# A cross-attention and FFN block on one core: 32 small matmuls in front, and the first loads dealt out anew over two DMA queues

## The chip, the cores and the metric

The kernel runs on one core of a Trainium2 chip. The metric is the device time of one execution in microseconds (us). Engines are named as in the profile: PE (TensorE matmul; PEld is its weight load), DVE (VectorE), ACT (ScalarE), POOL (GpSimd), SP (SyncE, which issues DMAs here). ACT issues DMAs too; `SPq` and `ACTq` are the issuing instructions of the two.

## The reference

`x` and `ctx_2048` are float32, 64 x 64 x 256. The reference is a cross-attention and then a gated FFN, each on a layer norm, each added to its input:

```python
x = x + _L0_xattn_ref(_layernorm(x), ctx_2048, Wq, Wkv, Wout, bout)   # 8 heads of 64; Wq 512x64, Wkv 1024x64, Wout 64x512
x = x + _L0_ffn_ref(_layernorm(x), gate_w, up_w, down_w, gate_s, up_s, down_s)   # 704 inner rows, scales per row

q = einsum('oc,bcn->bon', Wq, x); k, v = split(einsum('oc,bcm->bom', Wkv, context))
sim = einsum('bhdi,bhdj->bhij', q, k); attn = softmax(sim)
out = einsum('oc,bcn->bon', Wout, einsum('bhij,bhdj->bhid', attn, v)) + bout
g = (x @ gate_w.T) * gate_s;  u = (x @ up_w.T) * up_s;  y = ((silu(g) * u) @ down_w.T) * down_s
```

## The kernel before

The 64 batches run as 32 pairs. A pair puts two batches on the 128 partitions; its two batches are called `a` and `b`. All float32 values are carried as a float16 and a float16 rest (`_hi`, `_lo`), and a product is three float16 matmuls.

The order of the work is written out by hand. Each engine has three scripts: `..._BEFORE` (the fill), `..._ORDER` (the loop body, run for two pairs at a time) and `..._AFTER`. An item such as `k:b.0` is the step `k`, batch `b`, pair 0. `walk` goes through a script and calls the function that the item's name stands for; each engine works strictly in its own order, and semaphores hold an instruction until what it reads is there.

The steps at the start that matter here, with the lines of the profile:

- **Loads.** SP: `load_qk` (L629, L631: Wq, and the K half of Wkv twice), `load_x` (L587), `load_vo` (L634, L636: Wout, and the V half of Wkv twice), `load_c` (L591, the context), `load_pair` (L595). ACT: `load_gu` (L573 to L577: gate and up weights of the FFN, their last 64 rows, and their scales). A DMA adds 16 to a semaphore when it has landed; `ld_a` is that of `load_qk`, `ld_b` of `load_vo`, `ld_f` of all eight FFN loads.
- **Weights of the attention.** On PE `set_a` (L663, eight float32 matmuls, Wk^T Wq), `set_t` (L671, Wout transposed), `set_b` (L678). ACT copies the result of `set_t` out (`wout_t`); DVE splits those of `set_a` and `set_b` into two float16 parts (`split_a`, `split_b`: L983 and L985).
- **FFN weights.** DVE multiplies them by their scales (`scale_gu`: L1000 to L1006, 14 instructions) when `ld_f` is full. In DVE's order this stands between `split_a` and `split_b`, and ahead of everything of the attention.
- **First pair.** DVE, POOL and ACT normalise x (`stats` L1067, `mean`, `eps`, `rstd` L1220 on POOL, `nmr` L1079, `xn` L924 on ACT). ACT rounds x and the context to float16 (`x_hi`, `c_hi`), POOL forms the rests (`x_lo` L1208, `c_lo` L1215), SP moves all four into `xc` (`move.0`, L606 and L607).
- **Then** PE computes keys (`k:b.0`, L761 and L755), ACT rounds them (`k_hi`), DVE forms the rest (`k_lo:b.0`, L1056), and PE computes scores for the row maxima (`mx`, L720), which DVE reduces (`max`, L1028). SP moves the keys into `km`, and with those `s:3a.0` can begin (L708, L709).

The front of the five scripts:

```python
ACT_BEFORE: load_gu.0 xn.0 xn.1 x_hi.0 c_hi.0 x_hi.1 wout_t.0 c_hi.1 ones:0.0 ones:1.0 k_hi:b.0 k_hi:a.0 ...
DVE_BEFORE: ones:3.0 ones:2.0 stats.0 mean.0 stats.1 eps.0 mean.1 eps.1 nmr.0 nmr.1 split_a.0 scale_gu.0
            stats.2 mean.2 eps.2 split_b.0 nmr.2 k_lo:b.0 max:3b.0 max:2b.0 k_lo:a.0 ...
POOL_BEFORE: rstd.0 rstd.1 c_lo.0 x_lo.0 x_lo.1 c_lo.1 rstd.2 ...
PE_BEFORE:  set_a.0/n6 set_t.0/n2 set_b.0/n2 k:b.0/f3 k:a.0/f0 mx:1b.0/w12 ...
```

Of the kernel before, what the change touches and what calls it, by code (L numbers as in the profile page):

```python
# [13 lines left out]
SC = 16.0  # L14
BODY = 4
FIRST_FULL = 6

def orders(text):

# [25 lines left out]
def banks_of(where):  # L45

    if where[0] == "n":
# [51 lines left out]
    xt.6/n0 down.5/n1 s:0a.8/w2 s:2b.8/w1 gu:1.6/n0 mx:1a.9/w23  # L99
""")  # L100
ACT_BEFORE = script("""
    load_gu.0 xn.0 xn.1 x_hi.0 c_hi.0 x_hi.1 wout_t.0 c_hi.1 ones:0.0 ones:1.0 k_hi:b.0 k_hi:a.0 c_hi.2 xn.2
    ffn_hi:3.0 max_row:b.0 g_hi:b.0 x_hi.2 ffn_hi:0.0 max_row:a.0 c_hi.3 k_hi:b.1 exp:3a.0 exp:2a.0 k_hi:a.1
    p_hi:2a.0 exp:3b.0 g_hi:a.0 p_hi:3a.0 exp:1a.0 exp:1b.0 exp:0b.0 p_hi:1b.0 exp:0a.0 p_hi:0b.0 g_hi:b.1
    exp:2b.0 p_hi:3b.0 max_row:b.1 ffn_hi:4.0 p_hi:0a.0 p_hi:1a.0 ffn_hi:1.0 p_hi:2b.0 max_row:a.1 k_hi:b.2
# [62 lines left out]
    sum:2b.7 p_lo:1a.8 p_lo:0a.8 p_lo:2b.8  # L168
""")
SP_BEFORE = script("""  # L170
    load_qk.0 load_x.0 load_x.1 load_vo.0 load_c.0 load_pair.0 load_x.2 load_x.3 load_c.1 move.0 load_c.2 move.1
    move_lo:b.0 move_hi:a.0 load_x.4 load_c.3 load_down.0 move_hi:b.0 move_lo:a.0 move_hi:a.1 move_lo:b.1
    move_hi:b.1 move.2 move_lo:a.1 load_x.5 load_c.4 move_hi:a.2 move_hi:b.2 move_lo:a.2 load_pair.1 move.3
    load_pair.2 move_lo:b.2 move_lo:b.3 load_c.5 move_hi:b.3 load_x.6 move_lo:a.3 load_x.7 move_hi:a.3 load_c.6
# [60 lines left out]
ALL_ORDERS = (PE_ORDER, ACT_ORDER, DVE_ORDER, POOL_ORDER, SP_ORDER)  # L235
ALL_BEFORE = (PE_BEFORE, ACT_BEFORE, DVE_BEFORE, POOL_BEFORE, SP_BEFORE)
ALL_AFTER = (PE_AFTER, ACT_AFTER, DVE_AFTER, POOL_AFTER, SP_AFTER)
SETUP = {"load_qk", "load_vo", "load_down", "load_gu", "set_a", "set_t", "set_b", "ffn", "wout_t", "ffn_hi", "ones",
         "split_a", "split_b", "scale_gu", "scale_d", "ffn_lo"}


# [24 lines left out]
def xattn_ffn(nc, x, ctx_in, wq, wkv, wout, bout, gate_w, up_w, down_w, gate_s, up_s, down_s, out):  # L266
    NB, C, N = x.shape
    HID = wq.shape[0]
    D = 64
# [16 lines left out]
    with ExitStack() as stack:  # L286
# [3 lines left out]
        def sem(name):  # L290
            return stack.enter_context(nc.semaphore(name))

        ident = sb("ident", [P, P])
# [22 lines left out]
        xn = sb("xn", [P, 2, N])  # L316
# [37 lines left out]
        wk2, wv2 = raw(H, 2, D), raw(H, 2, D)  # L354
        wq_sb, wout_sb, woutT = raw(H, D), raw(HC), raw(HC)
# [11 lines left out]
        h_hi, h_lo = view(FT + 1, P, dt=F16), view(FT, P, dt=F16)  # L367
# [15 lines left out]
        def bank(n):  # L383
            return duo[n // 2][:, n % 2 * 512:n % 2 * 512 + 512]

        ld_a, ld_b, ld_f = sem("ld_a"), sem("ld_b"), sem("ld_f")
        ld_x = [sem(f"ld_x{i}") for i in range(2)]
        ld_c = [sem(f"ld_c{i}") for i in range(2)]
        mv_x = [sem(f"mv_x{i}") for i in range(4)]
# [181 lines left out]
        def load_gate_or_up(eng, n):  # L571
            w_ap, dst, s_ap, col = ((gate_w, gate_raw, gate_s, gs_col), (up_w, up_raw, up_s, us_col))[n]
            eng.dma_start(dst[:, 0:FT, :], w_ap[0:FT * P].rearrange("(k p) n -> p k n", p=P)).then_inc(ld_f, 16)  # L573
            eng.dma_start(tail_raw[n * TAIL:(n + 1) * TAIL, :], w_ap[FT * P:INTER]).then_inc(ld_f, 16)
            eng.dma_start(col[:, 0:FT], s_ap[0:FT * P].rearrange("(k p) -> p k", p=P),
                         allow_slow_non_contiguous=True).then_inc(ld_f, 16)
            eng.dma_start(ts_col[n * TAIL:(n + 1) * TAIL, :],  # L577
                         s_ap[FT * P:INTER].rearrange("(p a) -> p a", a=1)).then_inc(ld_f, 16)

        @block.sync  # L580
        def _(sp):
            def rows(src, pr):
                return src[bass.ds(pr.g * BODY + 2 * pr.off, 2)].rearrange("b c n -> (b c) n")

            def load_x(pr, k):
                wait(sp, done["xn"], count("xn", pr.back(2)))
                sp.dma_start(x_in[:, pr.off % 2, :], rows(x, pr)).then_inc(ld_x[pr.off % 2], 16)  # L587

            def load_c(pr, k):
                wait(sp, done["c_lo"], count("c_lo", pr.back(2)))  # L590
                sp.dma_start(c_in[:, pr.off % 2, :], rows(ctx_in, pr)).then_inc(ld_c[pr.off % 2], 16)  # L591

            def load_pair(pr, k):
                wait(sp, done["x2"], count("x2", pr.back(2)))
                sp.dma_start(x_pair[:, pr.off % 2, :], rows(x, pr)).then_inc(ld_p[pr.off % 2], 16)  # L595

            def store(pr, k):
                sp.wait_ge(done["finish"], count("finish", pr))
                sp.dma_start(rows(out, pr), y_out[:, pr.off % 2, :]).then_inc(st_y[pr.off % 2], 16)

            def move_pair(pr, k):
                sp.wait_ge(done["c_lo"], count("c_lo", pr))
                sp.wait_ge(done["x_lo"], count("x_lo", pr))
                for odd, e in enumerate(batches_of(pr)):
                    slot, own = e.off % 4, stage[odd * D:(odd + 1) * D, pr.off % 2]
                    sp.dma_start(xc[0:D, slot], own).then_inc(mv_x[slot], 16)  # L606
                    sp.dma_start(xc[D:P, slot, 1:4:2, :], own[:, 1:3, :]).then_inc(mv_x[slot], 16)  # L607

            def move_hi(e, k):
                slot = e.off % 4  # L610
                sp.wait_ge(done["k_hi"], count("k_hi", e))
                for odd in range(2):
                    src = kk_hi[odd * D:(odd + 1) * D, slot].rearrange("d j n -> d (j n)")
                    sp.dma_start(km[0:D, slot, odd], src.unsqueeze(1).to_broadcast([D, 2, H // 2 * N])).then_inc(mv_k[slot], 16)

            def move_lo(e, k):
                slot = e.off % 4
                sp.wait_ge(done["k_lo"], count("k_lo", e))
                for odd in range(2):
                    src = kk_lo[odd * D:(odd + 1) * D, e.off % 2].rearrange("d j n -> d (j n)")  # L620
                    sp.dma_start(km[D:P, slot, odd, 0], src).then_inc(mv_k[slot], 16)

            does = {"load_x": load_x, "load_c": load_c, "load_pair": load_pair, "store": store, "move": move_pair,
                    "move_hi": move_hi, "move_lo": move_lo}

            kv = wkv.rearrange("(s h d) c -> s d h c", s=2, d=D)

            def load_qk(e, k):
                sp.dma_start(wq_sb, wq.rearrange("(h d) c -> d h c", d=D)).then_inc(ld_a, 16)  # L629
                for c in range(2):  # L630
                    sp.dma_start(wk2[:, :, c, :], kv[0]).then_inc(ld_a, 16)  # L631

            def load_vo(e, k):
                sp.dma_start(wout_sb, wout).then_inc(ld_b, 16)  # L634
                for c in range(2):
                    sp.dma_start(wv2[:, :, c, :], kv[1]).then_inc(ld_b, 16)  # L636

            def load_down(e, k):
                down = down_w.rearrange("(k p) i -> p k i", p=P)
                sp.dma_start(down_raw[:, :, 0:INTER], down).then_inc(ld_d, 16)  # L640
                sp.dma_start(down_raw[:, :, INTER:INTER + TAIL], down[:, :, FT * P:INTER]).then_inc(ld_d, 16)
                sp.dma_start(ds_col[:], down_s.rearrange("(k p) -> p k", p=P),
                             allow_slow_non_contiguous=True).then_inc(ld_d, 16)
                for n in range(2):
                    sp.dma_start(bout_col[n * D:(n + 1) * D, :], bout.rearrange("(p a) -> p a", a=1)).then_inc(ld_d, 16)

            does.update({"load_qk": load_qk, "load_vo": load_vo, "load_down": load_down})

            def turn(e, item, at, nxt_e, nxt):
                does[item[0]](e, item[1])  # L650

            walk(sp, 4, turn)
            for slot in range(2):
                sp.wait_ge(st_y[slot], NPAIR // 2 * 16)

        @block.tensor
        def _(pe):
            mm = nc.tensor.matmul
# [6 lines left out]
                last.then_inc(set_done["set_a"], 1)  # L665

            def set_t(e, k, where):
                pe.wait_ge(ld_b, 3 * 16)
                pe.wait_ge(const_done, 1)
                for h in range(H):  # L670
                    last = nc.tensor.transpose(tile_at(where)[0:D, h * D:(h + 1) * D], wout_sb[:, h * D:(h + 1) * D],  # L671
                                               ident[0:D, 0:D])
                last.then_inc(set_done["set_t"], 1)

            def set_b(e, k, where):
                pe.wait_ge(set_done["wout_t"], 1)
                for h in range(H):
                    last = mm(tile_at(where)[:, h * D:(h + 1) * D], wv2[:, h].rearrange("d a c -> d (a c)"),  # L678
                              woutT[:, h * D:(h + 1) * D], start=True, stop=True)
                last.then_inc(set_done["set_b"], 1)  # L680
# [162 lines left out]
            def turn(e, item, at, nxt_e, nxt):  # L843
                bank_free(pe, e, at)
                does[item[0]](e, item[1], item[4])

            pe.wait_ge(memset_done, 2)
            walk(pe, 0, turn)

        @block.scalar  # L850
        def _(act):
# [6 lines left out]
                    last = copy(km[D:D + H, slot, odd, 1].rearrange("p (j n) -> p j n", n=N), diag)  # L858
                return last

            def load_gu(e, k):
                load_gate_or_up(act, 0)
                load_gate_or_up(act, 1)

            def wout_t(e, k):
                act.wait_ge(set_done["set_t"], 1)
# [82 lines left out]
            def h_round(pr, r):  # L949
# [5 lines left out]
                else:  # L955
# [3 lines left out]

            does = {"exp": exps, "p_hi": p_round, "k_hi": k_round, "g_hi": g_round, "max_row": max_row_copy,  # L960
                    "c_hi": c_round, "xn": ln_apply, "x_hi": x_round, "xn2": ln2_apply, "xt_hi": xt_round,
                    "tanh": tanh, "h_hi": h_round, "load_gu": load_gu, "wout_t": wout_t, "ones": ones, "ffn_hi": ffn_hi}

            def turn(e, item, at, nxt_e, nxt):
                does[item[0]](e, item[1])
# [293 lines left out]
```

## Time before, and its profile

| what | us |
|---|---|
| time, median of 3 runs | 945.95 (945.73 to 946.46) |
| time of the profiled execution | 950.58 |
| its span, first to last instruction | 948.8 |
| PE busy | 851.5 |
| DVE, ACT, POOL busy | 753.5, 759.1, 765.9 |
| first matmul | 8.22 |
| first matmul of the first pair (`k:b.0`) | 19.53 |

The profile shows one execution, which took 4.63 us more than the median of the others (950.58 - 945.95). Times in the trace count from the first instruction, so a step at 19.53 stands 19.53 us into the span of 948.8.

### The profile page before, as it was taken

Reading aid. Unit: us, or ns where it says so; the run is one execution under the profiler, and the core shown is the slowest. Engines: PE = TensorE matmul, PEld = TensorE weight load, DVE = VectorE, ACT = ScalarE, POOL = GpSimd, SP = SyncE. Lnnn points to the kernel's source line nnn. Section 1 sums busy time; section 2 is a strip of 40 time slices with the busy share of each in tenths; the row PEclk is TensorE's granted clock in tenths of the full one; section 3 lists DMA queues with packets and bytes.
Section 4 is the critical chain, followed back from the end, with each engine's and each line's share of the span. In section 5 each row is a group of like instructions: output and inputs, shape, how many; then the busy total and the mean of one; then the engine's idle time right before and its main releaser. Section 6 shows DMA issues by size and latency. Waiting matters only on the chain.

```text
span 948.8 us, 32482 instructions
## 1 busy us (share of the span) xinstructions
PE 851.5 (90%) x12458; PEld 669.3 (71%) x12458; DVE 753.5 (79%) x1279; ACT 759.1 (80%) x1036; POOL 765.9 (81%) x586
## 2 busy tenths in 40 slices
PE   5778999999999797997979979799797997999996
PEld 3346777777777685776767767577675776787785
DVE  6888988888988587786878858778597786888855
ACT  4579999998899598796978959779597795998882
POOL 3179998988999689696996969959699696999992
PEclk9989999999999899998989979899799998999999
DMA  7524434333433144331443414433144331443300
GB/s 172 143 59 111 107 93 118 96 85 85 113 100 99 48 107 108 78 90 49 107 108 79 107 31 107 108 79 102 35 107 108 79 99 39 107 107 85 96 8 18
DMA packets 68223, 84.94 MB, mean 90 GB/s; under 512 B 13104, under 2 KB 39088, under 8 KB 68080
## 3 DMA queue, kind: packets, MB, share of 16 engines
q1 hardware_dynamic: 65136, 81.30, 34.2%
q8 instruction: 125, 2.05, 0.9%
q10 hardware_dynamic: 2944, 1.45, 0.6%
q14 instruction: 18, 0.15, 0.0%
HBM read 15.60 MB, written 4.19 MB: 21 GB/s over the span
## 4 chain that ended last, share of the span: by engine, by line
PE 60%; issue 11%; DVE 10%; POOL 7%; ACT 6%; DMA 3%; SPq 2%; DVEq 0%; ACTq 0%; POOLq 0%
PE duo L708 9%; PE duo L825 9%; PE duo L709 9%; PE duo L836 6%; PE duo L720 5%; POOL p_lo L1185 5%; PE duo L738 4%; PE duo L740 4%; PE duo L739 4%; DVE nmax L1028 3%; PE duo L784 3%; ACT p_f L883 2%; PE duo L761 2%; PE duo L778 2%; ACT kk_hi L853 1%
## 5 line engine op out<-in xcount | busy, mean ns | idle before, releaser
L1185 POOL TENSOR_TENSOR p_lo<-p_f,p_hi 128x1024 f16<-128x1024 f32 x256 | 542.4, 2135 | 74.3 <-ACT p_hi L853 74.3
L1028 DVE TENSOR_REDUCE nmax<-duo 128x4 f16<-128x1024 f32 x256 | 308.0, 1220 | 53.6 <-PE duo L720 52.5
L883 ACT ACTIVATE p_f<-duo 128x1024 f32<-128x1024 f32 x256 | 252.1, 1029 | 23.6 <-PE duo L709 13.9
L853 ACT ACTIVATE p_hi<-p_f 128x1024 f16<-128x1024 f32 x256 | 265.1, 1059 | 0.6
L708 PE MATMUL duo<-xc,km 128*128 128x256 f16 x1024 | 239.2, 275 | 4.2 <-DMA km<-kk_lo 1.0
L709 PE MATMUL duo<-xc,km 72*128 72x256 f16 x1024 | 238.7, 274 | 0.0
L738 PE MATMUL duo<-g_hi,p_hi 128*128 128x65 f16 x2048 | 199.0, 195 | 1.4 <-POOL p_lo L1185 1.0
L739 PE MATMUL duo<-g_lo,p_hi 128*128 128x64 f16 x2048 | 198.8, 193 | 0.0
L740 PE MATMUL duo<-g_hi,p_lo 128*128 128x65 f16 x2048 | 198.6, 194 | 0.0
L738 PEld LDWEIGHTS duo<-g_hi,p_hi 128*128 128x128 f16 x2048 | 187.3, 98 | 4.0 <-issue 1.4
L739 PEld LDWEIGHTS duo<-g_lo,p_hi 128*128 128x128 f16 x2048 | 186.9, 99 | 0.8
L740 PEld LDWEIGHTS duo<-g_hi,p_lo 128*128 128x128 f16 x2048 | 186.9, 97 | 0.0
L825 PE MATMUL duo<-xt_hi,gu_hi 128*128 128x128 f16 x704 | 138.5, 235 | 31.2 <-issue 28.6
L825 PE MATMUL duo<-xt_lo,gu_hi 128*128 128x128 f16 x704 | 138.0, 235 | 22.1 <-issue 22.1
L1200 POOL TENSOR_TENSOR heads<-heads 128x512 f32<-128x512 f32 (+1 forms) x128 | 127.8, 1000 | 33.4 <-DVE heads L1044 30.7
L825 PE MATMUL duo<-xt_hi,gu_lo 128*128 128x128 f16 x704 | 138.2, 235 | 0.0
L708 PEld LDWEIGHTS duo<-xc,km 128*128 128x128 f16 x1024 | 100.6, 98 | 49.5 <-ACT p_f L883 14.4
L709 PEld LDWEIGHTS duo<-xc,km 72*128 72x128 f16 x1024 | 100.7, 98 | 16.0 <-issue 0.3
L1114 DVE SCALAR_TENSOR_TENSOR late<-late,duo 128x256 f32<-128x256 f32 x64 | 35.3, 552 | 93.1 <-ACT late L946 92.6
L825 PEld LDWEIGHTS duo<-xt_hi,gu_hi 128*128 128x128 f16 x704 | 74.7, 106 | 43.3 <-issue 37.0
L946 ACT ACTIVATE late<-duo 128x256 f32<-128x256 f32 x64 | 31.2, 487 | 80.8 <-PE duo L825 80.7
L720 PE MATMUL duo<-kk_hi,xc 64*128 64x512 f16 x512 | 79.5, 389 | 15.1 <-DVE nmax L1028 7.0
(94 smaller groups left out, 1462.1 us busy)
## 6 DMA issues: line engine op xcount, KB each, us to landing
km<-kk_hi SPq DMA_DIRECT2D x128, 256.0 KB, 3.9
km<-kk_lo SPq DMA_DIRECT2D x128, 128.0 KB, 2.5
xc<-stage SPq DMA_DIRECT2D x64, 128.0 KB, 2.4
x_in<-in_x_dram SPq DMA_DIRECT2D x32, 128.0 KB, 2.2
c_in<-in_ctx_dram SPq DMA_DIRECT2D x32, 128.0 KB, 3.0
x_pair<-in_x_dram SPq DMA_DIRECT2D x32, 128.0 KB, 2.2
xc<-stage SPq DMA_DIRECT2D x64, 64.0 KB, 2.1
out_dram<-late SPq DMA_DIRECT2D x32, 128.0 KB, 2.4
```

What stands on the lines that cost most here:

```text
L708: mm(o, km[:, slot, h % 2, 0, at:at + P], xc[:, slot, 1, :], start=True, stop=False)
L709: last = mm(o, km[0:D + H, slot, h % 2, 1, at:at + P], xc[0:D + H, slot, 0, :], start=False, stop=True)
L720: last = mm(duo[int(where[1 + odd])][:, hp * 512:(hp + 1) * 512], xc[part, slot, 1, it * P:(it + 1) * P], kk_hi[part, slot, 2 * hp:2 * hp ...
L738: mm(o, ph, gh, start=jt == 0, stop=False)
L739: mm(o[:, 0:D], ph, gl, start=False, stop=False)
L740: last = mm(o, pl, gh, start=False, stop=jt == IT - 1)
L825: last = mm(o, a[:, j, w, :], b[:, j, :], start=n == 0, stop=n == len(passes) - 1)
L853: return nc.scalar.activation(o, i, ACT.Copy)
L883: nc.scalar.activation(p_f[:, e.off % 2, u].rearrange("p h n -> p (h n)"), in_bank("s", e, u), ACT.Exp).then_inc(done["exp"], 1)
L1028: V.tensor_reduce(nmax[:, e.off % 2, it, 4 * odd:4 * odd + 4], in_bank("mx", e, it, odd).rearrange("p (h n) -> p h n", n=N), AX_X, ALU.max ...
L1185: G.tensor_tensor(row(p_lo[:, e.off % 2, u]), row(p_f[:, e.off % 2, u]), row(p_hi[:, e.off % 2, u]), ALU.subtract).then_inc(done["p_lo"], 1)
L1200: G.tensor_tensor(o, a, b, ALU.add).then_inc(done["sum"], 1)
```

## The change

PE issues 32 float32 matmuls of the identity by its own first 32 columns before anything else, as soon as POOL has built the identity (`const_done`). Nothing reads their result. The first loads change their queue and their order: the K and V weights and Wout go out on ACT, ahead of the gate weights; SP keeps Wq, and behind it come x, both contexts and the up weights. `set_t` now waits for Wout alone, and the wait for the V weights stands in front of `set_b`.

```diff
@@ -102 (ACT) and -171 (SP) @@
 ACT_BEFORE = script("""
-    load_gu.0 xn.0 xn.1 x_hi.0 c_hi.0 x_hi.1 wout_t.0 c_hi.1 ...
+    load_kvo.0 load_gate.0 xn.0 xn.1 x_hi.0 c_hi.0 x_hi.1 wout_t.0 c_hi.1 ...
 SP_BEFORE = script("""
-    load_qk.0 load_x.0 load_x.1 load_vo.0 load_c.0 load_pair.0 load_x.2 load_x.3 load_c.1 move.0 load_c.2 move.1
+    load_q.0 load_x.0 load_x.1 load_c.0 load_c.1 load_up.0 load_pair.0 load_x.2 load_x.3 move.0 load_c.2 move.1
...
-            def load_qk(e, k):
+            def load_q(e, k):
                 sp.dma_start(wq_sb, wq.rearrange("(h d) c -> d h c", d=D)).then_inc(ld_a, 16)
...
+            def load_up(e, k):
+                load_gate_or_up(sp, 1)
...
             def set_t(e, k, where):
-                pe.wait_ge(ld_b, 3 * 16)
+                pe.wait_ge(ld_o, 16)
...
             def set_b(e, k, where):
                 pe.wait_ge(set_done["wout_t"], 1)
+                pe.wait_ge(ld_b, 2 * 16)
...
+            pe.wait_ge(const_done, 1)
+            for _ in range(WARM):
+                mm(bank(0)[:, 0:WARM_N], ident[:], ident[:, 0:WARM_N], start=True, stop=True)
             pe.wait_ge(memset_done, 2)
             walk(pe, 0, turn)
...
+            def load_kvo(e, k):
+                for c in range(2):
+                    act.dma_start(wk2[:, :, c, :], kv[0]).then_inc(ld_a, 16)
+                act.dma_start(wout_sb, wout).then_inc(ld_o, 16)
+                for c in range(2):
+                    act.dma_start(wv2[:, :, c, :], kv[1]).then_inc(ld_b, 16)
+
+            def load_gate(e, k):
                 load_gate_or_up(act, 0)
-                load_gate_or_up(act, 1)
```

`WARM` and `WARM_N` are both 32. Line numbers differ a little between the two programs.

ACT's program, its start, before (`late` holds the raw FFN weights, `p_f` the raw attention weights):

```order
L573 DMA late<-in_L_ffn_gate_w_dram 128x5x256
L574 DMA late<-in_L_ffn_gate_w_dram 64x256
L575 DMA gs_col<-in_L_ffn_gate_s_dram 128x5x1
L577 DMA ts_col<-in_L_ffn_gate_s_dram 64x1
L573 DMA late<-in_L_ffn_up_w_dram 128x5x256
L574 DMA late<-in_L_ffn_up_w_dram 64x256
L575 DMA us_col<-in_L_ffn_up_s_dram 128x5x1
L577 DMA ts_col<-in_L_ffn_up_s_dram 64x1
L924 ACT_TABLE_LOAD
```

The same place of ACT's program after the change:

```order
L864 DMA p_f<-in_L_xattn_Wkv_dram 64x8x64 x2
L865 DMA p_f<-in_L_xattn_Wout_dram 64x512
L867 DMA p_f<-in_L_xattn_Wkv_dram 64x8x64 x2
L574 DMA late<-in_L_ffn_gate_w_dram 128x5x256
L575 DMA late<-in_L_ffn_gate_w_dram 64x256
L576 DMA gs_col<-in_L_ffn_gate_s_dram 128x5x1
L578 DMA ts_col<-in_L_ffn_gate_s_dram 64x1
L931 ACT_TABLE_LOAD
```

ACT issues nine loads instead of eight ahead of its table load: five of the attention's weights have come in front, and the four of the up weights have gone.

SP's program, its start up to the first move into `xc`, before:

```order
L629 DMA p_f<-in_L_xattn_Wq_dram 64x8x64
L631 DMA p_f<-in_L_xattn_Wkv_dram 64x8x64 x2
L587 DMA x_in<-in_x_dram 128x256 x2
L634 DMA p_f<-in_L_xattn_Wout_dram 64x512
L636 DMA p_f<-in_L_xattn_Wkv_dram 64x8x64 x2
L591 DMA c_in<-in_ctx_dram 128x256
L595 DMA x_pair<-in_x_dram 128x256
L587 DMA x_in<-in_x_dram 128x256 x2
L591 DMA c_in<-in_ctx_dram 128x256
L606 DMA xc<-stage 64x1024
```

The same place of SP's program after the change:

```order
L628 DMA p_f<-in_L_xattn_Wq_dram 64x8x64
L588 DMA x_in<-in_x_dram 128x256 x2
L592 DMA c_in<-in_ctx_dram 128x256 x2
L574 DMA late<-in_L_ffn_up_w_dram 128x5x256
L575 DMA late<-in_L_ffn_up_w_dram 64x256
L576 DMA us_col<-in_L_ffn_up_s_dram 128x5x1
L578 DMA ts_col<-in_L_ffn_up_s_dram 64x1
L596 DMA x_pair<-in_x_dram 128x256
L588 DMA x_in<-in_x_dram 128x256 x2
L607 DMA xc<-stage 64x1024
```

The first x now stands second instead of fourth, the first context fourth instead of ninth, and the second context no longer waits behind the second pair's x; the up weights have come in between them and `x_pair`.

## Rows read from the trace of the kernel before

**Rows 1.** Chain that ended last, in order of time: start us, us, what.

```profile
6.17 7.34 DMA c_in<-in_ctx_dram
...
15.46 0.52 SPq L606
...
19.53 1.01 PE duo L761 x4
...
22.18 1.23 DVE kk_lo L1056
...
32.66 4.96 DMA km<-kk_lo
```

**Rows 2.** Timeline of DVE, 8 to 26 us.

```profile
start us, us, engine line op out<-in xcount [idle before <-releaser]
...
10.00 0.43 DVE L1067 BATCH_NORM_STATS2 stats<-x_in 128x6 f32<-128x256 f32 x1 [0.56 <-DMA x_in<-in_x_dram]
...
12.63 0.69 DVE L985 TENSOR_TENSOR a_lo<-duo,a_hi 128x512 f16<-128x512 f32 x1
13.24 0.16 DVE L1000 TENSOR_SCALAR gs_col<-gs_col 128x5 f32<-128x5 f32 x1
...
14.09 0.76 DVE L1004 TENSOR_SCALAR late<-late,gs_col 128x256 f32<-128x256 f32 x1
...
17.84 0.34 DVE L1006 TENSOR_SCALAR late<-late,ts_col 128x256 f32<-128x256 f32 x1
18.11 0.41 DVE L1067 BATCH_NORM_STATS2 stats<-x_in 128x6 f32<-128x256 f32 x1
...
20.22 0.20 DVE L1079 TENSOR_SCALAR nmr<-mv,rstd 128x1 f32<-128x1 f32 x1
22.18 1.22 DVE L1056 TENSOR_TENSOR kk_lo<-duo,kk_hi 128x1024 f16<-128x1024 f32 x1 [1.75 <-ACT kk_hi L853]
```

**Rows 3.** Four stretches: us, busy us per engine (instructions), granted clock, DMA share, GB/s.

```profile
core 0: us, PE busy (x) PEld busy (x) DVE busy (x) ACT busy (x) POOL busy (x), PEclk, DMA share, GB/s
4.00:12.00 8.00, 3.65 (x16) 3.49 (x16) 2.66 (x11) 1.81 (x3) 1.31 (x3) 1.00 1.22 259
34.90:38.20 3.30, 1.81 (x17) 0.98 (x16) 3.12 (x4) 2.83 (x4) 0.00 (x0) 1.00 0.41 96
38.30:41.70 3.40, 3.40 (x19) 2.11 (x18) 1.51 (x3) 1.82 (x2) 0.00 (x0) 0.50 0.01 2
41.80:45.00 3.20, 2.61 (x20) 1.09 (x16) 2.48 (x4) 3.03 (x5) 0.13 (x1) 1.00 0.17 38
```

**Rows 4.** DMA issues from 6.1 to 6.7 us: KB each, us to landing.

```profile
issues: line engine op xcount, KB each, median us to landing
...
c_in<-in_ctx_dram SPq DMA_DIRECT2D x1, 128.0 KB, 7.3
ts_col<-in_L_ffn_up_s_dram ACTq DMA_DIRECT2D x1, 0.2 KB, 8.1
```

**Rows 5.** Timeline of POOL, 0 to 60 us and 8 to 22 us.

```profile
1.19 0.29 POOL L1173 TENSOR_SCALAR_AFFINE_SELECT ident<-ident 128x128 f32<-128x128 f32 x1 [0.25 <-POOL ident L1171]
...
14.02 0.68 POOL L1215 TENSOR_TENSOR stage<-c_in,stage 128x256 f16<-128x256 f32 x1 [2.31 <-ACT stage L853]
...
16.01 0.71 POOL L1215 TENSOR_TENSOR stage<-c_in,stage 128x256 f16<-128x256 f32 x1
```

**Rows 6.** Timeline of PE, 8 to 24 us.

```profile
8.22 3.65 PE L663 MATMUL duo<-p_f 64*128 64x64 f32 x16 [8.22 <-DMA p_f<-in_L_xattn_Wkv_dram]
13.38 1.06 PE L671 MATMUL duo<-ident,p_f 64*64 64x64 f32 x8 [1.51 <-DMA p_f<-in_L_xattn_Wkv_dram]
15.21 3.64 PE L678 MATMUL duo<-p_f 64*128 64x64 f32 x16 [0.77 <-ACT p_f L853]
```

**Rows 7.** Timeline of ACT, 5 to 24 us.

```profile
5.02 1.27 ACTq L577 DMA_DIRECT2D ts_col<-in_L_ffn_up_s_dram  x1
6.32 1.28 ACT L924 ACT_TABLE_LOAD   x1 [6.32 <-issue]
11.47 1.12 ACT L924 ACTIVATE xn<-x_in,nmr,rstd 128x256 f32<-128x256 f32 x2 [3.87 <-DVE nmr L1079]
...
14.47 0.59 ACT L853 ACTIVATE p_f<-duo 64x512 f32<-64x512 f32 x1 [0.23 <-PE duo L671]
...
15.88 3.88 ACT L853 ACTIVATE km<-ident 8x1024 f16<-8x1024 f32 x4
```

More of the change, by code:

```diff
@@ L16 @@
 FIRST_FULL = 6
+WARM, WARM_N = 32, 32
 def orders(text):
@@ L101 @@
 ACT_BEFORE = script("""
-    load_gu.0 xn.0 xn.1 x_hi.0 c_hi.0 x_hi.1 wout_t.0 c_hi.1 ones:0.0 ones:1.0 k_hi:b.0 k_hi:a.0 c_hi.2 xn.2
+    load_kvo.0 load_gate.0 xn.0 xn.1 x_hi.0 c_hi.0 x_hi.1 wout_t.0 c_hi.1 ones:0.0 ones:1.0 k_hi:b.0 k_hi:a.0 c_hi.2 xn.2
     ffn_hi:3.0 max_row:b.0 g_hi:b.0 x_hi.2 ffn_hi:0.0 max_row:a.0 c_hi.3 k_hi:b.1 exp:3a.0 exp:2a.0 k_hi:a.1
@@ L237 @@
 ALL_AFTER = (PE_AFTER, ACT_AFTER, DVE_AFTER, POOL_AFTER, SP_AFTER)
-SETUP = {"load_qk", "load_vo", "load_down", "load_gu", "set_a", "set_t", "set_b", "ffn", "wout_t", "ffn_hi", "ones",
+SETUP = {"load_q", "load_up", "load_down", "load_kvo", "load_gate", "set_a", "set_t", "set_b", "ffn", "wout_t", "ffn_hi", "ones",
          "split_a", "split_b", "scale_gu", "scale_d", "ffn_lo"}
@@ L384, in bank @@
             return duo[n // 2][:, n % 2 * 512:n % 2 * 512 + 512]
-        ld_a, ld_b, ld_f = sem("ld_a"), sem("ld_b"), sem("ld_f")
+        ld_a, ld_o, ld_b, ld_f = sem("ld_a"), sem("ld_o"), sem("ld_b"), sem("ld_f")
         ld_x = [sem(f"ld_x{i}") for i in range(2)]
@@ L624, in _ @@
                     "move_hi": move_hi, "move_lo": move_lo}
-            kv = wkv.rearrange("(s h d) c -> s d h c", s=2, d=D)
-            def load_qk(e, k):
+            def load_q(e, k):
                 sp.dma_start(wq_sb, wq.rearrange("(h d) c -> d h c", d=D)).then_inc(ld_a, 16)
[L630 to L636, printed above, removed]
+            def load_up(e, k):
+                load_gate_or_up(sp, 1)
             def load_down(e, k):
@@ L645, in load_down @@
                     sp.dma_start(bout_col[n * D:(n + 1) * D, :], bout.rearrange("(p a) -> p a", a=1)).then_inc(ld_d, 16)
-            does.update({"load_qk": load_qk, "load_vo": load_vo, "load_down": load_down})
+            does.update({"load_q": load_q, "load_up": load_up, "load_down": load_down})
             def turn(e, item, at, nxt_e, nxt):
@@ L859, in head_ones @@
                 return last
-            def load_gu(e, k):
+            kv = wkv.rearrange("(s h d) c -> s d h c", s=2, d=D)
+            def load_kvo(e, k):
[5 more added lines that the diff above has]
+            def load_gate(e, k):
                 load_gate_or_up(act, 0)
-                load_gate_or_up(act, 1)
             def wout_t(e, k):
@@ L961, in _ @@
                     "c_hi": c_round, "xn": ln_apply, "x_hi": x_round, "xn2": ln2_apply, "xt_hi": xt_round,
-                    "tanh": tanh, "h_hi": h_round, "load_gu": load_gu, "wout_t": wout_t, "ones": ones, "ffn_hi": ffn_hi}
+                    "tanh": tanh, "h_hi": h_round, "load_kvo": load_kvo, "load_gate": load_gate, "wout_t": wout_t, "ones": ones, "ffn_hi": ffn_hi}
             def turn(e, item, at, nxt_e, nxt):
```

## The prediction

> **What bounds the kernel now.** The change touches the first 20 us of 948.8 alone, so I read the chain that ended last, from the front. Its first long piece is the landing of the first context: issued at 6.17, 7.34 us under way, there at 13.5 [rows 1]. From there ACT, POOL and SP bring it into `xc` (first move at 15.46), PE starts `k:b.0` at 19.53, and DVE starts `k_lo:b.0` at 22.18 [rows 1]. Behind that point SP issues without a pause until the keys of `a` are under way at 32.66, and PE's first scores wait for them [rows 1]. I therefore take **the start of `k_lo:b.0`, 22.18, as the mark**: what it gains, all behind it gains, since what follows waits for compute and not for a load that arrives at a fixed time.
>
> The timeline of DVE says how much the mark can gain. Ahead of `k_lo:b.0` DVE sat idle for 1.75 us, waiting for ACT's rounded keys [rows 2]. Before that it was busy without a gap from `a_lo` on: `scale_gu` from 13.24 to 18.18 (17.84 + 0.34), then until 20.42 (20.22 + 0.20) with `stats.2` to `nmr.2` and `split_b` [rows 2]. So if the first pair's keys came 5 us earlier, the mark would still stand behind DVE's work on the FFN weights, which this change loads last.
>
> **The loads.** From 4 to 12 us the DMA engines are full: share 1.22, 259 GB/s [rows 3]. The same bytes must come, so the order decides. The last FFN load was issued at 5.02 and landed 8.1 us later, at 13.1 [rows 4, 7]. Now both contexts go ahead of the up weights, 256 KB, where before the first came beside the last FFN loads and the second after them. At 259 GB/s that is 0 us if nothing more comes in front and 1.0 us if both do. I take 0.6: the first was half in already. `ld_f` is full at 13.7 (13.1 to 14.1).
>
> The attention's operands come earlier. With 384 KB ahead on each queue, second x included, and data flowing from about 2 us, 768 KB take 3.0 us; with about 1 us to land, x is there at 6 to 7 instead of 10.00 [rows 2, 3], and the contexts before ACT wants them. Then ACT itself is late: nine issues instead of eight, which ended at 6.3 (about 0.7 each), then the table load of 1.28, so `xn.0` starts at about 8.3 instead of 11.47 [rows 7]. From `xn.0` to the first move it took 3.99 (15.46 - 11.47) and 0.62 of that was the wait for the context, so the move goes out at about 11.7 and the keys can start 4.07 later (19.53 - 15.46), at 15.8 [rows 1, 7]. If the FFN loads still fill the engines when the moves go, that is up to a microsecond more. The mark would stand 2.65 behind the keys (22.18 - 19.53), at 18.4 to 19.4; the FFN weights hold it longer, below.
>
> The Trainium skill ("DMA: Bandwidth & Descriptors", section "Issuing engines are not separate DMA queues") speaks against the change: DMAs of several issuing engines end on the same 16 engines and interleave, and a second issuer saves its issue time alone. The share of 1.22 agrees. By that rule the sum of the loads keeps its 13 us, and only the order pays.
>
> **The 32 matmuls.** They start at 1.5, when the identity is built (1.19 + 0.29) [rows 5]. The trace has no matmul of this shape. A float32 matmul of the program is two in the trace (`set_a`, eight calls, 16 matmuls), so there are 64. Below: `set_t`, half the weight columns, has 8 in 1.06, about 0.11 each when the tail of the last is left out; above: `set_a`, the same 128 weight columns but 64 moving instead of 32, has 16 in 3.65, about 0.21 each [rows 6]. Those are paces at the lower level of the clock: `set_a` and `set_b` take 3.65 and 3.64, and four matmuls of 256 columns in `k:b.0` take 1.01 [rows 1, 6], 0.21 being 256 columns at 1.2 GHz. (The column of the granted clock prints 1.00 there; these paces speak against it.) If 32 moving columns save half of what 64 cost over the weights' share, a pair costs 0.16, the middle. At the low level throughout, the front then ends between 8.3 (64 x 0.107) and 15.2 (64 x 0.213), the middle at 11.7.
>
> The Trainium skill ("TensorE: Matmul & The Clock Gate", section "LDWEIGHTS (loading the stationary operand)") has a load cost its columns over 1.2 GHz whatever the rows, 107 ns here. By that, an estimate, 64 loads alone take 6.8 us, the lower bound above.
>
> Whether the clock rises on the way is open. For it: PE worked without a gap from 38.3 to 41.7 at a granted 0.50, and from 41.8 it had 1.00 [rows 3]. Against it: `set_a` and `set_b` each ran back to back for 3.65 and did not speed up [rows 6]. The front is longer than either, so I take it to rise, about halfway: the front ends at 1.5 + 32 x 0.16 + 32 x 0.08 = 9.2, or at 11.7 with 0.213.
>
> **What the front holds up.** PE works in order: `set_a`, `set_t`, `wout_t` on ACT, `set_b`, then `k:b.0`. At the low level these take 3.65 + 1.06 + 0.59 + 3.64 and 0.25 of gaps, 9.2 [rows 6, 7]; at the high level, PE's 8.35 halved, 5.0. Before, they lay under the wait for the context. The mark follows from the latest of three:
>
> - DVE behind the FFN weights: `scale_gu` took 4.94, of which four instructions took 0.76 instead of 0.34, starting 0.68 instead of 0.27 apart, all while POOL ran from 14.02 to 16.72 [rows 2, 5]. POOL's first three steps now lie ahead of it. Without them it takes 4.94 - 4 x 0.41 = 3.3, with the fourth 3.7; then 2.24 up to the end of `nmr.2` (18.18 to 20.42). From 13.7 that is 13.8 + 3.7 + 2.2 = **19.7**. But DVE starts it behind `split_a`, 1.45 after `set_a` (12.63 + 0.69 against 8.22 + 3.65): with the front at 11.7 and a high clock that is 11.7 + 1.85 + 1.45 + 5.95 = **20.95**.
> - PE: end of the front + 9.2 + 0.1 + 2.65, at the low level: front + **11.95**.
> - ACT: `wout_t`, `c_hi.1` (0.42), `ones` (3.88 [rows 7]), `k_hi` (1.02); with a high clock front + 8.5, never the latest.
>
> **The sum.** With the clock up: mark at 19.7 (front at 9.2) to 20.95 (at 11.7), a gain of 2.5 to 1.2. I take 2.1, nearer the former, since half the moving columns should cost less than `set_a`'s pace. Span 948.8 - 2.1 = 946.7; profiled execution 950.58 - 2.1 = 948.5; less the 4.63 by which it stands above the median, **943.8**. The 32 matmuls themselves cost nothing here, hidden under the wait for the weights up to about 6 us and for the FFN weights behind that.
>
> **Rivals.** (1) *Slower: the front outlasts its cover.* The clock stays low and 64 pairs take `set_a`'s pace. The front ends at 15.2, the mark stands at 15.2 + 11.95 = 27.15, 5.0 late: 950.9. It decides where front + 11.95 passes 22.18: a front that ends after 10.2 at the low level. For it: `set_a`'s pace may be set by its 128 weight columns, which the front has too. Chance 0.17. (2) *The same, half as bad:* low clock, pace 0.16, front ends at 11.7, mark at 23.65, 1.5 late: 947.4. Chance 0.14. (3) *The loads change places and nothing comes earlier,* the skill's rule in its strict form: the second x and the context land at 10.00 and 13.5 as before [rows 1, 2], because the attention's weights on ACT's queue fill each stretch. The mark stays at 22.18: 945.9. Against it: the FFN loads that went ahead of them on ACT's queue are now behind. Chance 0.07.
>
> **Numbers.** The forecast has 0.62, with its own range 942.4 (`ld_f` at 13.1, front hidden: mark at 18.9) to 945.2. Leaving out rival 1 and a little below, the range is 942.4 to 948.6. A measurement of this kernel tells 0.2%, 1.9 us, from no change: 944.06 and 947.84 are the marks. Of the forecast's 0.62 about two thirds lie below 944.06; rival 2 and 3 lie mostly inside, rival 1 and a part of rival 2 above: faster 0.40, same 0.38, slower 0.22.
>
> **What would show it.** Right: 64 matmuls from 1.5, their spacing halving on the way, done by 9 to 12; x's statistics starting at 6 to 7; L1000 at about 14 with four fewer slow rows behind; `k_lo:b.0` at 19.7 to 21 with no idle time of DVE ahead; all later steps earlier by the same. Wrong: a spacing of 0.21 to the end, `set_a` after 12, and DVE idle ahead of `k_lo:b.0`; or L1000 later than 14.5, the loads being slower than counted; or a mark that gains 2 us and a span that does not, if something later than 60 us is bound by a step that doesn't shift.

## The result, and the profile after

| kernel | median us | runs | ratio to before, 95% |
|---|---|---|---|
| before | 946.21 | 945.73 to 953.19 (4) | |
| after the change | 880.58 | 879.56 to 881.70 (4) | 0.929 (0.925 to 0.934) |

The change makes the kernel 7% faster: some 66 us, where 2 were forecast and a front that outlasts its cover was to cost 5. The profiled execution of after took 879.56 (span 877.8). That of before stood above its median (the table ahead of the prediction), so the two traces lie 71.0 us apart (948.8 - 877.8) where the medians lie 65.6 apart.

I first looked where the prediction had looked. Timeline of PE in after:

```profile
1.54 13.86 PE L845 MATMUL duo<-ident 128*128 128x32 f32 x64 [1.54 <-POOL ident L1180]
15.33 3.67 PE L658 MATMUL duo<-p_f 64*128 64x64 f32 x16
18.80 1.06 PE L666 MATMUL duo<-ident,p_f 64*64 64x64 f32 x8
20.58 3.64 PE L674 MATMUL duo<-p_f 64*128 64x64 f32 x16 [0.73 <-ACT p_f L852]
24.15 1.04 PE L757 MATMUL duo<-xc,a_hi 128*128 128x256 f16 x4
```

Timeline of DVE in after, the rows that answer to [rows 2], and the first statistics:

```profile
5.18 0.43 DVE L1074 BATCH_NORM_STATS2 stats<-x_in 128x6 f32<-128x256 f32 x1 [0.39 <-DMA x_in<-in_x_dram]
...
6.83 0.43 DVE L1074 BATCH_NORM_STATS2 stats<-x_in 128x6 f32<-128x256 f32 x1 [1.00 <-DMA x_in<-in_x_dram]
...
19.04 0.69 DVE L990 CAST a_hi<-duo 128x512 f16<-128x512 f32 x1 [10.25 <-PE duo L658]
...
20.37 0.16 DVE L1007 TENSOR_SCALAR gs_col<-gs_col 128x5 f32<-128x5 f32 x1
...
26.83 1.22 DVE L1063 TENSOR_TENSOR kk_lo<-duo,kk_hi 128x1024 f16<-128x1024 f32 x1 [0.56 <-ACT kk_hi L852]
```

The 64 matmuls took 13.86 us, 0.217 each, and everything of the first pair stands behind them: the keys at 24.15 (before 19.53 [rows 1]), the mark at 26.83 (before 22.18 [rows 2]). The column of the granted clock prints 1.00 for this stretch, as it did for `set_a` before [rows 3]; that the clock was at its lower level is read from the pace of `set_a` right behind, 3.67 us as in [rows 6]. The statistics of the first two x are taken at 5.18 and 6.83 (before at 8.80 and 10.00), and DVE then waits 10.25 us for `set_a`. This is rival 1 almost to the number (27.15), and by itself it would make the kernel slower. The 66 us come from elsewhere.

PE's branch back to the top of its loop parts the span into three: the fill and the first of the ten passes, nine passes, and the rest. Windows of before (us, busy us per engine, granted clock, DMA share, GB/s):

```profile
0.00:312.30 312.30, 281.98 (x3928) 212.23 (x3929) 268.82 (x434) 262.63 (x350) 251.68 (x199) 0.98 0.43 106
312.30:844.40 532.10, 474.22 (x6973) 377.77 (x6971) 408.92 (x701) 419.91 (x578) 428.98 (x326) 0.94 0.35 87
844.40:948.80 104.40, 95.30 (x1565) 79.31 (x1562) 75.75 (x144) 76.55 (x110) 85.27 (x63) 1.00 0.21 52
```

The same three of after:

```profile
0.00:311.30 311.30, 293.19 (x3992) 225.21 (x3993) 265.22 (x434) 262.04 (x350) 251.85 (x199) 0.99 0.43 107
311.30:772.10 460.80, 453.89 (x6972) 358.99 (x6970) 408.00 (x701) 419.57 (x578) 428.96 (x325) 1.00 0.38 98
772.10:877.80 105.70, 96.59 (x1566) 79.89 (x1563) 75.75 (x144) 76.62 (x110) 85.35 (x64) 0.98 0.21 52
```

All of the gain lies in the middle: 532.1 - 460.8 = 71.3 us, nine passes of 59.1 that became nine of 51.2, 7.9 each, though no instruction of a pass was changed. DVE, ACT and POOL are busy for as long in both. PE's part of the 71.3 us has two pieces: it stands idle for 51.0 us less (532.10 - 474.22 = 57.9 against 460.80 - 453.89 = 6.9), and the same matmuls keep it busy for 20.3 us less, at a granted clock of 1.00 instead of 0.94.

The chain of before shows what stood at the top of each pass. One of them (start us, us, what):

```profile
371.73 1.01 PE duo L825 x18
372.73 0.54 PE duo L720 x4
373.27 3.25 issue
376.52 0.71 PE duo L825 x5
377.23 2.07 issue
379.31 4.33 PE duo L825 x43
```

The branch begins at 372.3. PE runs four matmuls (the script's last item, issued ahead of the branch), stands still for 3.25 us, runs five more, stands still for 2.07. "issue" means that it waited for nothing that the profile shows: no semaphore, no data. The first stop is the branch itself. The branches of PE's sequencer (PEldq), in before and in after (least/median/most in ns; the tenth branch leaves the loop):

```profile
L562 PEldq COMPARE_BRANCH  x10: 79/3860/4183, 312.3 to 844.4; - x10
L563 PEldq COMPARE_BRANCH  x10: 83/215/238, 311.3 to 772.1; - x10
```

A branch back to the top takes 3.3 to 4.2 us in before and 0.21 to 0.24 in after. The waits of before (us in total, times, longest us):

```profile
DVE late L1114 <- ACT late L946: 92.6, 35, 8.5
ACT late L946 <- PE duo L825: 80.7, 18, 8.6
POOL p_lo L1185 <- ACT p_hi L853: 74.3, 22, 5.2
...
PE duo L825 <- issue: 50.8, 18, 3.5
```

Eighteen stops, two in each of nine passes, 50.8 us in all, or 5.6 a pass: nearly the whole of the 51.0 us by which PE stands idle longer. ACT waits for these matmuls, and DVE for ACT; POOL idles 74.3 us. In after PE has no such row, and POOL's largest group has lost its wait:

```profile
DVE late L1121 <- ACT late L953: 24.8, 26, 1.9
...
ACT late L953 <- PE duo L821: 12.2, 9, 3.6
...
PEld duo L821 <- issue: 7.7, 15, 1.2
...
POOL p_lo L1192 <- ACT p_hi L852: 4.1, 4, 2.5
```

What PE waited for shows in the part of the page on DMA queues, and in its slices of the granted clock. Before:

```profile
PEclk9989999999999899998989979899799998999999
...
q8 instruction: 125, 2.05, 0.9%
```

After:

```profile
PEclk9999999999999999999999999999999999999998
...
q8 instruction: 45, 0.74, 0.3%
```

q8 carries instructions, 16.4 KB a packet (2.05 MB / 125). After fetches 45 packets, and PE executes 26,330 instructions by the trace's records, of which nine passes of 1642 are repeats: 11,552 / 45 = 257, so a packet holds some 256 instructions of PE's program. Before fetches 80 more: by the times of the packets, 9 in each of nine passes, where after has none from 304.7 to 774.0 us. It loads its own loop again and again. In the pass shown two packets start at 373.3 and 377.0, one in the first stop and one just ahead of the second. I read this as PE standing because the next packet isn't there; the trace shows the times, not the wait itself.

The Trainium skill ("Runtime: NRT & Kernel Launch", section "Instruction fetch mechanics") says that instructions come in blocks of 16 KiB, 256 each, that PE's buffer has 128 KiB, and that a taken branch to a target outside the blocks held stops the engine for a fetch. The packets and the branches of 3.9 us agree. The same section speaks of a window of two blocks and sets PE apart only by the size of its buffer; here a loop of seven runs for 470 us without a fetch, so for PE the measurement speaks against two.

### The profile page after: what moved, and what is told of

Same layout as the page of the kernel before. It is cut to its first block, busy times and chain, and to the rows that moved or that the text cites. A ratio compares the mean times of both kernels' runs of the same rounds, so it can differ in the third digit from the quotient of the medians.

```text
span 877.8 us, 32610 instructions
## 1 busy us (share of the span) xinstructions
PE 843.7 (96%) x12522; PEld 664.1 (76%) x12522; DVE 749.0 (85%) x1279; ACT 758.2 (86%) x1036; POOL 766.2 (87%) x586
## 4 chain that ended last, share of the span: by engine, by line
PE 56%; DVE 18%; POOL 12%; issue 7%; ACT 4%; SPq 2%; DMA 1%; DVEq 0%; ACTq 0%; POOLq 0%
PE duo L704 10%; PE duo L705 9%; POOL p_lo L1192 8%; PE duo L832 6%; DVE nmax L1035 6%; PE duo L716 5%; PE duo L821 4%; PE duo L734 3%; PE duo L780 3%; PE duo L736 3%; PE duo L735 3%; POOL heads L1207 2%; PE duo L774 2%; PE duo L757 2%; ACT p_f L890 2%
## 5 line engine op out<-in xcount | busy, mean ns | idle before, releaser
L1035 DVE TENSOR_REDUCE nmax<-duo 128x4 f16<-128x1024 f32 x256 | 307.7, 1219 | 52.1 <-PE duo L716 51.2
L821 PE MATMUL duo<-xt_hi,gu_hi 128*128 128x128 f16 x704 | 121.4, 219 | 2.5 <-DVE xt_lo L1116 2.0
L821 PE MATMUL duo<-xt_lo,gu_hi 128*128 128x128 f16 x704 | 121.1, 219 | 0.0
L821 PE MATMUL duo<-xt_hi,gu_lo 128*128 128x128 f16 x704 | 121.1, 219 | 0.0
L1051 DVE TENSOR_TENSOR heads<-duo,rsum 128x512 f32<-128x512 f32 x128 | 88.0, 687 | 6.1
L1063 DVE TENSOR_TENSOR kk_lo<-duo,kk_hi 128x1024 f16<-128x1024 f32 x64 | 78.0, 1218 | 4.8 <-ACT kk_hi L852 2.4
L821 PEld LDWEIGHTS duo<-xt_hi,gu_hi 128*128 128x128 f16 x704 | 68.8, 98 | 14.1 <-issue 7.7
```

The lines of the kernel that those rows point to most:

```text
L821: last = mm(o, a[:, j, w, :], b[:, j, :], start=n == 0, stop=n == len(passes) - 1)
L1035: V.tensor_reduce(nmax[:, e.off % 2, it, 4 * odd:4 * odd + 4], in_bank("mx", e, it, odd).rearrange("p (h n) -> p h n", n=N), AX_X, ALU.max ...
```

## The experiments

**Theory.** A pass of the loop has 1642 instructions, 6.4 packets. Depending on where it begins in a packet it touches 7 or 8. With 7 it stays; with 8 it is fetched anew in every pass. The 32 float32 matmuls are 128 instructions (two weight loads and two matmuls each) and, by the theory, move the loop from 8 packets to 7. A small float16 matmul is two instructions. **Rivals:** the earlier loads made the gain; or the early matmuls made PE faster for the rest; or (later) the place of the loop's start alone decides, not the number of packets.

**One part of the change at a time, and another padding.** The first run is before with `WARM` only, the second is after with `WARM = 0`. The other two are before with small matmuls in front, N = 64 and N = 128:

```diff
             pe.wait_ge(memset_done, 2)
+            for _ in range(N):
+                mm(bank(0)[0:32, 0:32], ident16[:, 0:32], ident16[:, 0:32], start=True, stop=True)
             walk(pe, 0, turn)
```

The 32 matmuls alone:

> The kernel before, with the 32 float32 matmuls alone in front; the loads stay as they were. Placement theory: what counts is where PE's loop stands in PE's program. The trace of before has 125 packets of the instruction queue (16,384 bytes each) and fetches 8 to 9 of them in every pass of the loop, and PE stands still for 3.5 and 2.9 us at the top of each pass; that of after has 45 packets and none in the loop. The 128 instructions of the 32 matmuls (two weight loads and two matmuls each) move the loop. So the time is 876 to 884, the instruction packets some 45, and the granted clock shows no drop at the top of the passes. Rival, the loads: the earlier loads made the gain, and without them the time is 946 to 951 (the front now 4 to 5 us late). Rival, a warm engine: the early matmuls made PE faster for the rest; 876 to 884 too, so this run doesn't part it from the first.

The loads alone:

> The changed kernel without the 32 matmuls; the new loads alone. Placement theory: PE's loop stands where it stood before, so 943 to 947, some 125 instruction packets, and PE's two stops of 3.5 and 2.9 us at the top of each pass are back. The loads theory: 875 to 882. Warm engine: 943 to 947, as placement.

64 small matmuls:

> The kernel before with 64 small float16 matmuls in front (32 by 32 of the float16 identity, into a bank that nothing reads), 128 instructions of PE as the 32 float32 matmuls have, and PE busy with them for some 4 to 6 us in place of 13.9. Placement: same shift of 128 instructions, so as fast as after or better, 873 to 882, some 45 instruction packets. Warm engine: with less than half the work in front, and little of the array, most of the gain is gone, 910 to 947. The loads theory: 946 to 949.

128 small matmuls:

> The same with 128 small matmuls, 256 instructions: one whole packet of 256 instructions of 64 bytes, so the loop stands as far from a packet's boundary as before. Placement: slow again, 945 to 952, some 126 instruction packets and the stops back at the top of each pass. Warm engine, or any theory in which work in front is what helps: at least as fast as with 64. The loads theory: 946 to 952.

| kernel | median us | ratio to before, 95% | q8 packets |
|---|---|---|---|
| before, same chip | 944.73 | | (125) |
| 32 float32 matmuls, old loads | 880.68 | 0.932 (0.929 to 0.935) | 45 |
| new loads alone | 945.46 | 1.000 (0.998 to 1.002) | 125 |
| 64 small matmuls, old loads | 876.35 | 0.928 (0.926 to 0.931) | 45 |
| 128 small matmuls, old loads | 949.51 | 1.005 (1.003 to 1.008) | 126 |

The loads theory falls: they alone do nothing that can be measured, and without them the gain is whole. The warm engine falls too: 64 matmuls that take 1.89 us do as well as 64 that take 13.86, and 128, which are one whole packet of instructions, gain nothing. The waits of the loads alone have the stops back (PE in L821, `gu`):

```profile
PE duo L821 <- issue: 47.7, 18, 3.4
```

**Number of packets, or place of the start?** The first kernel leaves the start where it was and shortens the pass (of the six matmuls for each of 22 gate and up tiles of a pass it leaves out the four with the rests); the second has the start of the fast kernel and lengthens the pass:

```diff
@@ gate_up, before with nothing in front @@
+                    if not isinstance(pr.g, int):
+                        passes = passes[0::3]
@@ y_rows, before with the 64 small matmuls @@
+                if not isinstance(pr.g, int):
+                    for _ in range(48):
+                        mm(dst[0:32, 0:32], ident16[:, 0:32], ident16[:, 0:32], start=True, stop=True)
```

The short loop:

> The kernel before, nothing added in front, so that its loop begins where it did, 57 instructions ahead of a packet's boundary; but the gate and up projections in the loop leave out the products of the rests (44 tiles by 4 passes), 88 matmuls and 176 instructions of the 1642 of a pass. Theory of size: what counts is how many packets of 256 instructions a pass touches; 8 are one too many, 7 stay. 57 + 6 x 256 = 1593 is above the 1466 that are left, so the pass touches 7: about 45 instruction packets, no stops of 3 us at the top, time below 870 (the matmuls left out are worth something by themselves). Rival, the place of the start alone: the branch goes back to a spot late in a packet, and that is what costs; then 8 fetches a pass less one, some 110 to 125 packets, and the stops stay.

The long loop:

> The kernel before with the 64 small matmuls in front (876), so that the loop begins 185 instructions ahead of a boundary; and 2 x 48 small matmuls more in each pass, 192 instructions, some 2.8 us of PE a pass. Theory of size: the pass has 1834 instructions, more than 185 + 6 x 256 = 1721, so it touches 8 packets and is fetched anew in each pass: some 125 instruction packets or more, stops at the top of each pass, 935 to 975 us. Rival, the place of the start alone: no fetches in the loop, and 876 to 905 by the matmuls themselves.

The short loop took 873.06 us (0.919, 0.916 to 0.922) with 44 packets; the long one 949.62 (1.000, 0.998 to 1.003) with 126. So the place of the start alone does not decide: with the slow start a short pass stays, with a fast start a long pass is fetched anew. Nor does the place of the loop's end: 128 + 192 instructions put the long loop's end 64 further on in its packet than before has it, between 32 and 72 of the kernels with 16 and 36 small matmuls below, which are fast. The number of packets fits all. The nine passes of the short loop, in the view of windows:

```profile
308.30:766.50 458.20, 419.99 (x6176) 315.66 (x6177) 407.98 (x702) 418.46 (x578) 428.62 (x325) 1.00 0.38 98
```

PE does 34 us less here than in after (419.99 against 453.89), and the passes take 50.9 instead of 51.2: once the loop stays, PE's amount of work does not set the pace. The long loop's waits show a stop in each pass again, nine in all:

```profile
PEld duo L828 <- issue: 37.3, 15, 4.0
PE duo L828 <- issue: 29.0, 9, 3.5
```

**Where the edges lie.** Before, with 16, 36, 88 and 120 small matmuls (the diff above).

> The kernel before with 16 small matmuls in front: 32 instructions. By the fetches of the trace of before its loop begins 57 instructions ahead of a packet's boundary, to some 20 either way; here 25 ahead. 25 + 6 x 256 = 1561 is below the 1642 of a pass, so the pass touches 8 packets: slow, 943 to 952, some 125 instruction packets. If any padding in front helps: 880 to 930.

> 36 small matmuls, 72 instructions: 57 - 72 is past the boundary, so the loop begins 241 ahead of the next; 241 + 1536 = 1777 holds the pass in 7 packets. Fast: 873 to 880, some 45 instruction packets. If the gain grew with the work in front it would be about half of that with 64: 905 to 920.

> 88 small matmuls, 176 instructions: the loop begins 137 ahead; 137 + 1536 = 1673 still holds 1642. Fast: 873 to 881, some 45 packets.

> 120 small matmuls, 240 instructions: the loop begins 73 ahead; 73 + 1536 = 1609 does not hold 1642. Slow: 944 to 953, some 125 packets. A theory in which more work in front helps more has no place for a gain at 88 and none at 120.

| small matmuls | instructions added | us (median) | ratio to before, 95% | q8 packets |
|---|---|---|---|---|
| 16 | 32 | 876.58 | 0.926 (0.923 to 0.930) | 44 |
| 36 | 72 | 877.47 | 0.927 (0.924 to 0.931) | 44 |
| 88 | 176 | 883.63 (profiled) and 900.56 | | 54 |
| 120 | 240 | 941.05 | 0.995 (0.992 to 0.998) | 126 |

Two expectations were missed, and the misses mend a number. 16 was to be slow and is fast; 88 was to be fast and is so, in the profiled execution, in eight of nine passes. I had put the loop's start 57 instructions ahead of a packet's boundary, read from the moments at which packets were fetched. By the count of packets a start 26 to 31 ahead fits all: with 32 added it passes the boundary (fast); with 176 it stands 106 to 111 ahead, where a pass of 1642 just fits in 7 packets (106 + 6 x 256 = 1642); with 240, 256 and 0 it needs 8. This place was fitted after the runs, not foretold.

The second stop gives a check. The chain at the top of a pass, with 120 small matmuls:

```profile
370.66 3.04 issue
373.70 1.06 PE duo L825 x13
374.76 1.92 issue
```

Between the two stops lie five matmuls in before, five with 128 small ones, and thirteen here. Eight more are 16 instructions, and 240 is 16 short of a packet: the second stop moves with the packets' boundary, as the theory has it, while the first stays at the branch. But the records of PE between the branch and the second stop are 12, 13 and 29, not 26 to 31 in before. So the edge is known to some 15 instructions only, and 88 lies within that.

The kernel with 88 is the neatest witness, for it has both kinds of pass. Its windows: one pass; the first 8 and the following 10 us of the next; that next one whole; and the one behind:

```profile
514.40:565.70 51.30, 50.53 (x780) 40.00 (x778) 45.36 (x78) 46.63 (x65) 47.74 (x38) 1.00 0.38 97
565.70:573.70 8.00, 3.80 (x38) 3.21 (x36) 3.76 (x7) 3.92 (x7) 8.00 (x8) 0.76 0.35 88
573.70:583.70 10.00, 9.60 (x156) 7.99 (x155) 5.72 (x13) 5.75 (x9) 4.08 (x2) 0.85 0.01 2
565.70:623.70 58.00, 53.03 (x775) 42.55 (x773) 45.46 (x78) 46.41 (x65) 47.49 (x37) 0.94 0.35 88
623.70:674.90 51.20, 50.43 (x778) 39.87 (x776) 45.36 (x78) 46.53 (x65) 47.65 (x37) 1.00 0.38 97
```

One pass out of nine was fetched anew (54 packets instead of 45), and it took 58.0 us between neighbours of 51.3 and 51.2. Its branch took 4.72 us, the other eight 0.21 to 0.25. The granted clock falls to 0.76 and 0.85 in its first stretches, and the matmuls of `gu` stand 0.11 us apart where they stood 0.055. Before has the same in the pass shown above:

```profile
372.30:380.30 8.00, 2.67 (x27) 1.82 (x25) 3.76 (x7) 4.09 (x7) 8.00 (x8) 0.74 0.33 86
380.30:390.30 10.00, 9.51 (x162) 8.34 (x160) 5.41 (x11) 5.07 (x8) 4.25 (x3) 0.86 0.01 3
```

Of the 7.9 us a pass in before, the two stops are 5.6. The other 2.3 are PE's longer busy time (20.3 / 9), and the lower level of the clock behind the stops is where it arises; no run has the one without the other. Why the execution of 900.56 took longer, no trace shows; at 6.8 us a pass (58.0 - 51.2), two or three more passes fetched anew would give it, an estimate.

**The loads, with a front that hides.** After with 64 small matmuls in place of the 32, beside before with the same 64, on one chip:

> The changed kernel with the 32 float32 matmuls replaced by 64 small float16 matmuls: the same 128 instructions, but done at about 6.2 (64 from 4.28 took 1.89 us), ahead of the attention's weights (7.3). By placement the loop runs without fetches; and the loads' own gain shows at last: the mark at about 21.05, as in the run of the loads alone, against 22.56 with the old loads. So 873 to 876.5, below the changed kernel (880.6) and 0 to 2 us below the old loads with the same 64 matmuls. If the front has some other merit (13.9 us of work): 880 or more.

> The kernel before with the 64 small matmuls once more, beside the new loads with the same matmuls on one chip: 875 to 878, 0 to 2 us above it if a mark that is 1.5 us earlier is worth its whole 1.5 us; no difference if the loads' gain is lost later.

875.59 (0.922, 0.919 to 0.925) with the new loads and 874.78 (0.922, 0.920 to 0.924) with the old: no difference. DVE of the new loads says why:

```profile
10.90 0.69 DVE L991 TENSOR_TENSOR a_lo<-duo,a_hi 128x512 f16<-128x512 f32 x1
16.78 0.17 DVE L1006 TENSOR_SCALAR gs_col<-gs_col 128x5 f32<-128x5 f32 x1 [5.18 <-DMA ts_col<-in_L_ffn_gate_s_dram]
...
22.19 1.22 DVE L1062 TENSOR_TENSOR kk_lo<-duo,kk_hi 128x1024 f16<-128x1024 f32 x1
```

The attention's operands are early, but DVE waits 5.18 us for the FFN weights, and the mark stands at 22.19, where before had it. In the run of the loads alone the same wait ended at 15.64 and the mark stood at 21.05. On one chip 64 small matmuls beat the 32 float32 ones, with the old loads, by 0.5% (876.35 against 880.68); after itself was not measured beside them. Among the kernels that leave nothing out, those with 64 and with 16 small matmuls have the lowest times found.

## Why the prediction was wrong

**The step that failed** is the first: "The change touches the first 20 us of 948.8 alone". It adds 128 instructions to PE's program ahead of the loop, and so touches every pass. Nothing in the 32 matmuls' work matters for the gain. The sum had no term for where code lies, and no rival either; I said what the matmuls cost as work and not what they are as code. What the runs showed in its place: nine passes of 51.2 us instead of 59.1, because a pass is no longer fetched anew. The rows were there: 50.8 us of "issue" at one line, 125 instruction packets, branches of 3.9 us, the notches of the granted clock. I read the chain from the front and stopped at 60 us. That the forecast named the right direction is luck: the loads it counted on gained nothing, and the front cost what rival 1 said.

Point by point, for what the prediction did speak of:

- *The pace of the matmuls:* 0.217 us a pair, the upper bound; I took between 0.16 and 0.21, and a clock that rises. By the paces it stayed low for 13.86 us. Rival 1 had both right.
- *The loads:* the second x's statistics at 6.83 (said 6 to 7 for the one that before has at 10.00; that was the second, not the first), `xn` at 9.22 (said 8.3), the first move at 12.38 (said 11.7): right in kind, up to 0.9 off. The FFN weights, with nothing else in the way, at 15.64 and 16.78 (said 13.7): this term was 1.9 to 3.1 us too small. Their last issue on ACT's queue starts at 6.40 to 7.03, where before it was 5.02 [rows 7], and lands 8.6 to 10.2 later instead of 8.1 [rows 4].
- *The latest of three:* that DVE behind the FFN weights would hold the mark is what the loads alone show, 21.05, above the 19.7 to 20.95 of the sum by the late weights.
- *"What the mark gains, all behind it gains":* it held between clean kernels. Old loads with 32 float32 matmuls have the mark at 26.88 and take 880.68; with 64 small ones 22.56 and 876.35. The mark is 4.3 later and the time 4.3 longer. So after carries some 4 us of rival 1's loss inside its gain of 66, an estimate from these two.
- *The range:* its low end is set a little low; a mark at 18.9 gives 945.95 - 3.28 = 942.7, not 942.4.
- *No gain of the loads:* the forecast's 2 us came to 0 (1.000, 0.998 to 1.002); a mark 1.1 us earlier is less than that measurement can tell.

## What to carry to other kernels

A loop on PE whose pass touches 7 or 8 instruction packets, depending on where it begins, gained or lost 7 to 8 us a pass here by what stands ahead of it; any edit of a fill, however cheap, can trip this, and two versions should be compared by their instruction packets before their edits are judged. Look at the queue of kind "instruction" first: if its packets are many more than the program has, a loop is being fetched again, and a branch of some us, PE's "issue" at the loop's top and a notch of the clock in each pass are its signs. Then shorten the body or shift it by a few dozen cheap instructions.

## What the runs showed of the hardware

- A pass of PE's loop that touches 7 packets of 256 instructions, by the fitted place of its start, is not fetched again (44 or 45 packets in a run); one that touches 8 is fetched again in each pass (125 or 126). At the edge, with 88 small matmuls, it happened in one pass of nine. Why 8 don't stay, the runs don't tell.
- PE's branch back to the top took 0.21 to 0.25 us where the loop stayed, and 3.3 to 4.7 where it was fetched again.
- 64 matmuls of 128 weight columns by 32 float32 columns take 0.217 us each, as much as with 64 columns [rows 6]; by the pace of `set_a` behind them, 3.67, 13.86 us of them back to back left the clock at the lower level. After 128 small float16 matmuls (3.56 us) `set_a` ran in 2.00 us where it takes 3.65 [rows 6], at a granted clock of 0.99; `set_t` then took 1.06 at 0.50, as in the other runs:

```profile
4.29 3.56 PE L849 MATMUL duo<-ident 128*32 128x32 f16 x128 [4.29 <-POOL neg_half L1181]
8.85 2.00 PE L663 MATMUL duo<-p_f 64*128 64x64 f32 x16 [1.00 <-DMA p_f<-in_L_xattn_Wkv_dram]
14.53 1.06 PE L671 MATMUL duo<-ident,p_f 64*64 64x64 f32 x8 [3.68 <-DMA p_f<-in_L_xattn_Wkv_dram]
```

  What in the two fronts makes this difference was not tried.
